# Adding expert outputs inside the next attention, writing out loops, and reordering a linear attention

### Which function is being tuned?

```python
for l in range(4):
    x = x + tanh(g_xattn[l]) * xattn[l](layernorm(x), ctx)   # l == 1: linear attention
    x = x + tanh(g_ffn[l])   * ffn[l](layernorm(x))          # l < 3: experts; l == 3: dense

def ffn1(x):                                   # l == 1; l == 2 alike, with a capacity
    probs = softmax(x @ Wr + br); expert = argmax(probs)
    h = relu(einsum('td,edh->teh', x, W1) + b1)
    y = einsum('teh,ehd->ted', h, W2) + b2
    return y[t, expert] * max(probs)
```

### Which lines change?

1. `combine` stays for layer one alone. For layers two and three its work is done inside the next attention, in groups of four batches: SyncE fetches a group of `outputs`, GpSimd weighs it and adds it to x (`feed_x`), VectorE takes the statistics of each batch (`old_stats`), GpSimd works out mean and reciprocal deviation of the group (`norm_scales`, with a power of -0.5). The attentions start five steps earlier for it, and the `rebuild_norm_scale` ahead of the attentions of layers three and four is gone.
2. The mask is loaded during the expert tiles, and prepared in four pieces inside the attention (`keys_on`).
3. The loops of `expert_tiles`, `combine` and `feed_forward` are written out.
4. In the linear attention VectorE's `mix_kv` moves to the end of its own round and `rectify_k` ahead of `add_x`, ScalarE's `roots_y` moves ahead of `keep_attT`, and TensorE's `outer` ahead of `turn_x` and `project`.

```diff
-def two_pass_attention(nc, sem, core, w, masked, later):
+def two_pass_attention(nc, sem, core, w, masked, later, raw):
...
+    fed = raw is not None
-    STEPS = range(-3, NB + 5)
+    STEPS = range(-8 if fed else -3, NB + 5)
...
+            def fetch(g):
+                wait(sp, x_fed, g - 3)
+                sp.dma_start(core.back4[g % 4][:].rearrange("p (n d) -> p n d", d=D),
+                             core.outputs[g * BLOCK * P:(g + 1) * BLOCK * P, :].rearrange("(n p) d -> p n d", p=P)).then_inc(back_in[g % 4], 16)
+
+            if fed:
+                fetch(0)
+                fetch(1)
             for n in range(NB):
+                if fed and n in (1, 2):
+                    fetch(n + 1)
+                if fed and n % 4 == 0 and 8 <= n:
+                    fetch(n // 4 + 2) if n // 4 + 2 < NB // 4 else None
                 load(n)
...
             def norm_x(n):
                 wait(dve, xT_ready, n - 1)
+                if fed:
+                    wait(dve, norm_ready, 2 * (n // 4) + 2)
...
+            def old_stats(n):
+                wait(dve, x_fed, n // 4 + 1)
+                nc.vector.bn_stats(tile_of(core.stats, n, 6), tile_of(core.x, n)).then_inc(stats_old, 1)
...
+            def keys_on(c):
+                part = slice(c * 8 * P, (c + 1) * 8 * P)
+                nc.vector.tensor_scalar(core.key_on[:, part], raw[:, part], core.pad[:, 0:1], core.pad[:, 1:2], ALU.mult, ALU.add).then_inc(key_ready, 1)
+
             for b in STEPS:
+                if fed and b == STEPS[0]:
+                    place_of_padding()
+                    keys_on(0)
+                if fed and there(b + 7):
+                    old_stats(b + 7)
+                if fed and b in (0, 8, 16):
+                    keys_on(b // 8 + 1)
                 if there(b - 4):
                     divide(b - 4)
...
                 if masked:
+                    wait(pool, key_ready, n // 8 + 1)
...
+            def feed_x(g):
+                wait(pool, back_in[g % 4], (g // 4 + 1) * 16)
+                back = core.back4[g % 4][:]
+                nc.gpsimd.tensor_tensor(back.rearrange("p (n d) -> p n d", d=D), back.rearrange("p (n d) -> p n d", d=D),
+                                        core.weights[0][:, 4 * g:4 * g + 4].rearrange("p (n o) -> p n o", o=1).to_broadcast([P, BLOCK, D]), ALU.mult).then_inc(x_part, 1)
+                wait(pool, x_part, g + 1)
+                xt = tile_of(core.x, g, BLOCK * D)
+                nc.gpsimd.tensor_tensor(xt, xt, back, ALU.add).then_inc(x_fed, 1)
+
+            def norm_scales(g):
+                wait(pool, stats_old, 4 * g + 4)
+                st = core.stats[:, g * 24:(g + 1) * 24].rearrange("p (n c) -> p n c", c=6)
+                mean, var, gap, rstd = (t[:, 4 * g:4 * g + 4] for t in (core.mean, core.var, core.half_gap, core.rstd))
+                nc.gpsimd.tensor_tensor(gap, st[:, :, 1], st[:, :, 4], ALU.subtract).then_inc(scale_part, 1)
...
+                nc.gpsimd.tensor_scalar(var, var, 1.0 / D, EPS, ALU.mult, ALU.add).then_inc(norm_ready, 1)
+                wait(pool, norm_ready, 2 * g + 1)
+                nc.gpsimd.tensor_tensor(rstd, var, core.minus_half[:], ALU.pow).then_inc(norm_ready, 1)
...
             for b in STEPS:
+                if b == -3:
+                    clear()
                 if there(b + 1):
                     spread_k(b + 1)
                 if b == 0:
                     pool.wait_ge(bo_ready, 1)
                 if there(b):
                     bias_x(b)
+                if fed and there(b + 8) and (b + 8) % 4 == 0:
+                    feed_x((b + 8) // 4)
+                if fed and there(b + 7) and (b + 7) % 4 == 3:
+                    norm_scales((b + 7) // 4)
...
-def turned_attention(nc, sem, core, w, src, later):
+def turned_attention(nc, sem, core, w, src, later, raw):
...
-    STEPS = range(-4, NB + 2)
+    STEPS = range(-9, NB + 2)
...
+                if there(b + 9) and (b + 9) % 4 == 0:
+                    feed_x((b + 9) // 4)
+                if there(b + 8) and (b + 8) % 4 == 3:
+                    norm_scales((b + 8) // 4)
...
-                if here(t - 1):
-                    mix_kv(t - 1)
                 if here(t):
                     invert(t)
                     scale_k(t)
                 if here(t - 1):
                     divide(t - 1)
+                if here(t):
+                    rectify_k(t)
                 if here(t - 3):
                     add_x(t - 3)
                 if here(t - 2):
                     stats_y(t - 2)
                 if here(t):
-                    rectify_k(t)
+                    mix_kv(t)
...
                     square_q(t)
+                if here(t - 3):
+                    roots_y(t - 3)
                 if here(t - 2):
                     keep_attT(t - 2)
                 if here(t - 3):
-                    roots_y(t - 3)
                     scale_y(t - 3)
...
                     turn_q(t)
+                    outer(t)
                 if here(t + 1):
                     turn_x(t + 1)
                     project(t + 1)
                 if here(t - 1):
                     scramble(t - 1)
-                if here(t):
-                    outer(t)
...
         known = {}
-        for c in range(-2, 8):
+        for c in range(-2, tiles + 2):
             step(Tile(0, c), known)
-        with eng.Fori(0, (tiles - 16) // 8) as i:
-            known = {}
-            for u in range(8):
-                step(Tile(i, 8 + u), known)
-        known = {}
-        for c in range(tiles - 8, tiles + 2):
-            step(Tile(0, c), known)
+            known.pop(c - 2, None)
...
-            for c in (0, 4, 8, 12):
+            for c in range(0, tiles, 4):
                 load(Tile(0, c))
-            with sp.Fori(0, (tiles - 16) // 8) as i:
-                load(Tile(i, 16))
-                load(Tile(i, 20))
+                if c == 16 and mask is not None:
+                    sp.dma_start(raw, mask.partition_broadcast(P)).then_inc(mask_in, 16)
...
-            with pe.Fori(0, NBLK // 2) as i:
+            for i in range(NBLK // 2):
...
-            norm_scale()
+            if l < 2:
+                phase[0] = f"norm{l}a"
+                norm_scale()
...
+            if l == 0:
                 phase[0] = f"combine{l}"
-                combine(nc, sem, core, copies, raw, a[f"mask{l + 1}"] if l else None, l == 1)
+                combine(nc, sem, core, copies)
```

More of the change, by code:

```diff
@@ L130, in two_pass_attention @@
     x_biased, x_new, stats_new = sem("x_biased"), sem("x_new"), sem("stats_new")
+    fed = raw is not None
+    back_in, x_part, x_fed, stats_old, scale_part, norm_ready, key_part, key_ready = [sem(f"back_in{k}") for k in range(4)], sem("x_part"), sem("x_fed"), sem("stats_old"), sem("scale_part"), sem("norm_ready"), sem("key_part"), sem("key_ready")
     B = core.two
@@ L210, in new_stats, with place_of_padding @@
                 nc.vector.bn_stats(tile_of(core.stats, n, 6), tile_of(core.x, n)).then_inc(stats_new, 1)
-            for b in STEPS:
+            def old_stats(n):
+                wait(dve, x_fed, n // 4 + 1)
+                nc.vector.bn_stats(tile_of(core.stats, n, 6), tile_of(core.x, n)).then_inc(stats_old, 1)
+            def place_of_padding():
+                aug = core.two.aug
+                nc.vector.scalar_tensor_tensor(out=core.pad[:, 0:1], in0=aug[:, 1:2], scalar=-2.0, in1=aug[:, 0:1], op0=ALU.mult, op1=ALU.subtract).then_inc(key_part, 1)
+                nc.vector.tensor_tensor(core.pad[:, 1:2], aug[:, 0:1], aug[:, 1:2], ALU.add).then_inc(key_part, 1)
+                dve.wait_ge(key_part, 2)
+                nc.vector.tensor_scalar(core.pad[:, 0:1], core.pad[:, 0:1], 1.0, None, ALU.add).then_inc(key_part, 1)
+                dve.wait_ge(key_part, 3)
+            def keys_on(c):
+                part = slice(c * 8 * P, (c + 1) * 8 * P)
+                nc.vector.tensor_scalar(core.key_on[:, part], raw[:, part], core.pad[:, 0:1], core.pad[:, 1:2], ALU.mult, ALU.add).then_inc(key_ready, 1)
+            for b in STEPS:
+                if fed and b == STEPS[0]:
[5 more added lines that the diff above has]
+                    keys_on(b // 8 + 1)
                 if there(b - 4):
@@ new lines, in norm_scales @@
+            def norm_scales(g):
[3 more added lines that the diff above has]
+                nc.gpsimd.tensor_tensor(gap, st[:, :, 1], st[:, :, 4], ALU.subtract).then_inc(scale_part, 1)
+                nc.gpsimd.tensor_tensor(mean, st[:, :, 1], st[:, :, 4], ALU.add).then_inc(scale_part, 1)
+                nc.gpsimd.tensor_tensor(var, st[:, :, 2], st[:, :, 5], ALU.add).then_inc(scale_part, 1)
+                wait(pool, scale_part, 7 * g + 2)
+                nc.gpsimd.tensor_tensor(gap, gap, gap, ALU.mult).then_inc(scale_part, 1)
+                nc.gpsimd.tensor_scalar(mean, mean, 0.5, None, ALU.mult).then_inc(scale_part, 1)
+                wait(pool, scale_part, 7 * g + 5)
```

(103 more changed lines are left out.)

### Where does the old version spend its time?

One profiled execution on the slowest core, in us unless ns is written; L12 is line 12 of the kernel. 1 busy time (PEld: TensorE's weight loads), 2 busy tenths in 40 slices (PEclk: granted clock), 3 DMA queues, 4 the chain that ended last, 5 costly groups with the idle time before them and its releaser, 6 DMA issues. The chain is left out here.

```text
span 1671.9 us, 41153 instructions
## 1 busy us (share of the span) xinstructions
PE 1250.0 (75%) x14170; PEld 1015.6 (61%) x14170; DVE 1023.1 (61%) x2496; ACT 804.4 (48%) x2268; POOL 550.7 (33%) x712
## 2 busy tenths in 40 slices
PE   4998996865999067660662999996089189999878
PEld 3786775545999067550551788875079156666656
DVE  5786774532555657641346688875045579999833
ACT  2554442323666056510341555541056079999943
POOL 3222220673445025416451333320734132232200
PEclk8999996887999578855785899996589679999989
DMA  6109600111221320001214000000121310000001
GB/s 206 30 24 155 107 4 1 40 51 56 65 63 54 102 95 20 1 0 44 75 59 170 27 13 12 14 3 1 51 61 57 110 32 11 10 11 10 2 13 38
DMA packets 100757, 79.47 MB, mean 48 GB/s; under 512 B 11504, under 2 KB 94448, under 8 KB 99696
## 3 DMA queue, kind: packets, MB, share of 16 engines
q1 hardware_dynamic: 91632, 58.86, 13.7%
q0 software_dynamic: 8960, 18.43, 3.3%
HBM read 46.71 MB, written 30.55 MB: 46 GB/s over the span
## 5 line engine op out<-in xcount | busy, mean ns | idle before, releaser
L270 ACT ACTIVATE big<-bankS 128x1024 f32<-128x1024 f32 x128 | 131.1, 1024 | 189.5 <-PE bankS L337 189.5
L1363 POOL DMA_INDIRECT outputs<-big,places x152 | 148.0, 974 | 179.7 <-DVE big L1396 173.6
L1413 ACT ACTIVATE key_on<-bankS,b 128x128 f32<-128x128 f32 x528 | 153.3, 369 | 101.4 <-PE bankS L1431 100.1
L1376 DVE COPY big<-w_big 128x512 f32 (+1 forms) x152 | 60.2, 396 | 206.5 <-PEq L1288 85.2
L186 DVE TENSOR_REDUCE xnT<-bankS 128x8 f32<-128x1024 f32 x128 | 156.4, 1222 | 35.3 <-PE bankS L330 35.2
L1431 PE MATMUL bankS<-key_on,big 128*128 128x128 f32 x1056 | 152.6, 286 | 14.8 <-issue 5.8
L330 PE MATMUL bankS<-kz,two 32*128 32x256 f32 x1024 | 154.5, 421 | 9.2 <-ACT two L299 4.9
L551 ACT ACTIVATE big<-big,top 128x128 f32<-128x128 f32 x512 | 152.9, 392 | 2.6 <-DVE top L474 2.6
L337 PE MATMUL bankS<-two 32*128 32x256 f32 x1024 | 148.6, 407 | 4.1 <-issue 3.0
L1431 PEld LDWEIGHTS bankS<-key_on,big 128*128 128x128 f32 x1056 | 134.8, 198 | 26.3 <-issue 19.1
L1280 POOL DMA_INDIRECT rows_in<-key_neg,slots x128 | 124.3, 971 | 70.3 <-issue 37.8
(11 more groups left out here) (294 smaller groups left out, 3138.4 us busy)
## 6 DMA issues: line engine op xcount, KB each, us to landing
big<-rows_in SPq DMA_DIRECT2D x38, 258.0 KB, 2.7
big<-outputs SPq DMA_DIRECT2D x16, 512.0 KB, 4.1
rows_in<-key_neg SPq DMA_DIRECT2D x5, 1548.0 KB, 15.8
ctxT<-in_ctxT SPq DMA_DIRECT2D x96, 64.0 KB, 1.8
w_big<-in_w SPq DMA_DIRECT2D x2, 2304.0 KB, 10.9
w_big<-in_w SPq DMA_DIRECT2D x2, 2048.0 KB, 10.2
outputs<-big,places POOLq DMA_INDIRECT x152
rows_in<-key_neg SPq DMA_DIRECT2D x2, 1032.0 KB, 20.2
```

The source lines that it names most:

```text
L270: nc.scalar.activation(B.probsT[n % 2][:, pair * 1024:(pair + 1) * 1024], ST[:], ACT.Exp).then_inc(expd, 1)
L1363: nc.gpsimd.indirect_dma_start(core.outputs, bass.IndirectOffsetOnAxis(ap=core.places[:, t:t + 1], axis=0), X.y[:, t % 8 * D:(t % 8 + 1) * ...
L1413: last = nc.scalar.activation(X.hT[t.in8 % 4][:, k * P:(k + 1) * P], S[t.slot][:, k * P:(k + 1) * P], w.act, bias=w.b1[:, bass.ds(e * C + ...
```

### What were the times without the change?

| | |
|---|---|
| time, median of 3 runs | 1679.98 us (1673.68 to 1679.98) |
| profiled execution, its own time | 1673.69 us |
| its span | 1671.9 us |
| TensorE matmul busy | 1250.0 us (75%) |
| VectorE busy | 1023.1 us (61%) |
| ScalarE busy | 804.4 us (48%) |
| GpSimd busy | 550.7 us (33%) |
| mean granted TensorE clock | 0.852 |

### What did the forecast say?

Four places, each bound differently: a bare chain before two attentions, weight loads idle on issue in the tiles, TensorE's wait for mixed keys. 26 + 12 + 8 + 5 - 12 = 39 us off 1680: 1641 us, 1616 to 1668 in 8 of 10.

### What happened to the run time?

Faster: a run takes 2.4% less time than it did.

| | before | after |
|---|---|---|
| time, median of 4 runs | 1678.87 us (1673.68 to 1679.98) | 1638.34 us (1633.75 to 1638.98) |
| ratio | | 0.9759, 95% interval 0.9731 to 0.9786 |
| span of the profiled execution | 1671.9 us | 1632.0 us |
| GpSimd busy | 550.7 us | 627.6 us |
| mean granted TensorE clock | 0.852 | 0.870 |

What follows compares the result with a forecast made beforehand.

Steps and rivals of the forecast that it cites:

- Way from the tiles to the next attention: Layers two and three's tiles to the following attention: a bare chain shortens by 13 us each, 26 us in all.
- Price of the moved work in layer three's attention: Every fourth batch GpSimd gets about 5 us more, which may cost 0.5 us in each of eight groups: 4 us.
- Price of the moved work in layer four's attention: VectorE waits only 0.19 us, so each batch pays about 0.2 us and four mask pieces 2 us: 8 us.
- Writing out the tiles: Expert tiles lose 13 loop trips; first product's weight loads idle 19.1 us on issue, of which 12 us go.
- Linear attention, 1 us in each of eight rounds: TensorE waits 2.81 us a round for mixed keys; the new order should give 8 us in all.
- Other loops, 5 us: The written-out loops other than the expert tiles' were to give 5 us.
- The way in which the time could have ended above that of before: Both attentions: spread keys held back 3 us a group (48 us), tiles give nothing, about 1692 us; slower at all 0.07.

### Why the prediction came out near, and which of its steps were off

The forecast was 1641 us, and the kernel took 1638.34. **The main causes are two: writing out the expert tiles' loops, worth 21.6 us, and adding the expert outputs inside the next attention, worth some 17 us net.** With the tiles' loops alone put back, the three tile phases took 21.6 us more; with the feeding alone left out, the stretches it touches took 17 us more in sum. The linear attention's order is worth about 4 us by its rounds. That makes some 43 us; the medians differ by 40.5 us, and the first attention, whose code is the same, took between 235.7 and 250.8 us in the profiles. The steps one by one:

- **Way from the tiles to the next attention, 26 us off for both: too small.** It was 34.1 and 33.3 us from the last scatter to the first normalized x and is 15.8 in both, 35.8 off. The forecast counted from the first fetched rows on, and the wait up to them became 1.3 us shorter as well. It also allowed 3 us in each for GpSimd's clearing, which falls behind the instants compared here: the first normalized x took 3.43 and 2.92 us while GpSimd cleared, and 0.67 us before. From the start of that x to the first reciprocal, layer three nevertheless took 34.9 us (36.5 before); layer four took 29.9 us (25.8 before), where VectorE, in order, also stood 2.70 us for GpSimd's sum of the third group. The first group's GpSimd work was put at 8 us and took 7.7.
- **Price of the moved work in layer three's attention, 4 us: 7.0 measured, and the mechanism was another.** The forecast took GpSimd's bunched work for the cost, 0.5 us in each of eight groups. What cost was not its amount but an order: VectorE's statistics of the new group stand at the head of its step, and waited 2.09 us for GpSimd's sum while the reciprocal behind them was ready to run. Five steps of 32 took 7.8 to 7.9 us and not 6.32. With GpSimd's sum one step earlier 6.5 of the 7.0 us vanished, though GpSimd did the same work.
- **Price of the moved work in layer four's attention, 8 us: too large; 1.9 us in the steady part.** The forecast charged 0.2 us of statistics a batch because VectorE waits only 0.19 us; but that wait was just long enough. Its idle time before the bias addition fell from 10.5 to 4.8 us, and the step stayed at 7.41 us. Only the two mask pieces inside the steady part show, 1.3 us each.
- **Writing out the tiles, 12 us: half the size, and read from the wrong row.** The 19.1 us that TensorE's weight loads idle on issue were taken as the bound. They fell by 10.1 us, while the phases gained 21. Nearer is all the idle time of these loads: 26.3 us before, 10.5 after, and 27.9 with the loops alone put back, 13.3 of it on issue and most of the rest for ScalarE. The price lies on VectorE as well, which reads the expert numbers of three tiles again at each head, and stands 0.55 to 0.76 us each time. Read again without a loop, they cost 8.7 us. The rest, 12.9 us, lies in the 13 trips, about 1.0 us each: at a trip's head VectorE's bias additions of two tiles stood 2.9 to 3.4 us apart, and behind the loops, where the numbers are read again without a further trip, 2.4 to 2.5 us, about as with the reading alone (2.3 to 2.4). The Trainium skill, in "Advanced Engine Details and Errata", Control Flow Timing, gives a compare-and-branch about 108 ns; measured here, a trip costs more than that alone, about 1.0 us without the reading. The Trainium skill, in "Runtime: NRT & Kernel Launch", Instruction fetch mechanics, says that a taken branch to instructions that aren't at hand stalls the engine until they are fetched; the 1.0 us would fit, but no run here shows the fetch itself.
- **Linear attention, 1 us in each of eight rounds: about 4 us, and not by the wait that was named.** Five of the seven distances between the rounds became 0.7 to 1.0 us shorter. That is 3.9 us in all. Between the two profiles the phase is 6.9 us shorter, but 1.5 of it is the first distance, 12.04 us after, where the four other profiles with the new order have 13.7 to 14.0 us and the two with the old 13.4 and 13.5; the rest lies outside the rounds. TensorE's wait of 2.81 us for the mixed keys fell to 0.17 us, but 1.69 us (for ScalarE) and 1.15 us (for VectorE) came in its place: 3.0 us a round, as much as before. What fell is TensorE's busy time, 10.9 to 10.0 us a round, at a granted clock of 0.88 before and 1.00 after. A window of one round before (window, its length, busy us of TensorE, its weight loads, VectorE, ScalarE and GpSimd, granted clock, DMA share, GB/s):

```profile
646.20:659.90 13.70, 10.89 (x75) 9.67 (x75) 9.90 (x36) 8.82 (x30) 7.55 (x15) 0.88 0.08 21
```

And one after:

```profile
641.20:654.20 13.00, 9.96 (x74) 8.68 (x74) 10.08 (x37) 8.93 (x32) 8.01 (x15) 1.00 0.09 24
```

- **Other loops, 5 us: no gain shows.** With them put back the two feed-forwards took 1.3 us more than after, but in the kernel before, with the same loops, 0.8 us less; the combine took the same.
- **Missed altogether: the blocks for norm scales behind the two attentions became longer**, by 2.2 and 1.4 us between the two traces. After the reciprocal VectorE waits for the block's end. Its timeline behind layer three's attention, before (0.61 us of idle time):

```profile
1139.28 1.88 DVE L1104 TENSOR_SCALAR key_neg<-x,mean,rstd 128x128 f32<-128x128 f32 x7 [0.61 <-PEq L101]
```

and after (2.73 us):

```profile
1113.51 1.63 DVE L1246 TENSOR_SCALAR key_neg<-x,mean,rstd 128x128 f32<-128x128 f32 x6 [2.73 <-PEq L101]
```

  In that block SyncE clears the semaphores of the phases since the last such block, and with the blocks ahead of the two attentions gone there are more of them. The traces show it: SyncE cleared 39 semaphores there before, from 1136.74 to 1138.94 us, and 74 after, from 1108.51 to 1113.20 us, and VectorE went on 0.3 us after the last of them in both. Behind layer four's attention it was 36 and 71.

The way in which the time could have ended above that of before (GpSimd's work holding back the keys by 3 us in each group of both attentions, and nothing from the tiles; by the forecast's own terms 1689 us and not 1692) did not come: a group cost 1.4 us, in five of eight groups of layer three.

So the total came near by luck: the steps' errors cancel. Between the two profiles, on the forecast's 39 us come 9.8 for the way between the phases, 9.2 for the tiles and 6.1 for layer four's steady part; off go 3.0 for layer three's steady part, 2.5 for the later starts, 1.1 for the linear attention, 5.8 for the other loops, 3.6 for the norm blocks and 9.7 for the first attention, which was longer in this trace though its code is the same. That is 38.4 us, beside 39.9 between the two spans; the remaining 1.5 us lie in stretches that the table of phases leaves out.

### What carries over to other kernels?

When a loop with data-dependent addresses is written out, count what every engine reads into registers again at each trip's head, not only the branch and not only TensorE's idle time. The shorter the tile, the less of it is covered: the head cost about 1 us where a tile takes 1.9 us and 2.3 us (9.3 us over four heads) where it takes 1.25. Work that is moved into a running pipeline is cheap where its engine has slack as long as the work (0.2 us in a wait of 0.19 us cost nothing), but an instruction that waits for another engine must not stand ahead of one that is on the path. Where an untouched phase varies by 15 us, phases are compared, not totals.

### What did the runs show of the hardware?

- Taking away TensorE's one wait of 2.81 us in a round left as much waiting in three shorter ones, and yet the round became shorter: with the waits at 0.17, 1.69 and 1.15 us the granted clock stayed at 1.00 (2.4 GHz), where before it was 0.88 on average, partly at 1.2 GHz. The first product of the round took 1.86 us before and 1.25 us after.
- GpSimd's power over 128x4 elements took 1.04 us, five times its other operations of that size (0.20 us).
- VectorE's first normalized x, which began within 0.1 us of GpSimd's clearing, took as long as that: 2.92 us beside 2.91 (layer four) and 3.43 beside 3.41 (layer three), in all five profiles with the feeding. In the two without it, the x took 0.67 us and the clearing 3.2 and 3.8 us.
- SyncE's clearing of 39 semaphores took 2.2 us, of 74 semaphores 4.7 us.
- The same first attention took 235.7 us where five large transfers in the background landed after a median of 15.3 us, 240.7 where after 15.8 us, and 246.1 to 250.8 where after 17.7 to 18.8 us. That the transfers are the cause was not tried.
